# Attention heads of a decoder layer: one exponential over three PSUM banks, TensorE by groups of three score blocks

**Profile.** One profiled execution on the slowest core, in us unless ns is written; L12 is line 12 of the kernel. 1 busy time (PEld: TensorE's weight loads), 2 busy tenths in 40 slices (PEclk: granted clock), 3 DMA queues, 4 the chain that ended last, 5 costly groups with the idle time before them and its releaser, 6 DMA issues.

```text
span 637.3 us, 14134 instructions
## 1 busy us (share of the span) xinstructions
PE 561.9 (88%) x4542; PEld 306.1 (48%) x4543; DVE 370.7 (58%) x980; ACT 394.0 (62%) x556; POOL 215.6 (34%) x240
## 2 busy tenths in 40 slices
PE   3995999999999999999998999979989489999920
PEld 2442333333333333333366777658546366666610
DVE  5786565565556555555544688787364824444426
ACT  4486999999999999999943645444111023333327
POOL 4000692692079100000024242271067614444420
PEclk9997999999999999999998999999799779999975
DMA  9913333444444433433226400000022234444348
GB/s 257 382 47 70 73 69 73 74 79 77 77 76 76 74 73 73 73 73 72 59 77 193 130 3 2 1 2 1 1 74 101 91 119 129 126 120 131 111 159 279
DMA packets 53450, 60.19 MB, mean 94 GB/s; under 512 B 10625, under 2 KB 44546, under 8 KB 53410
## 3 DMA queue, kind: packets, MB, share of 16 engines
q1 hardware_dynamic: 47506, 47.24, 31.0%
q0 software_dynamic: 3792, 10.36, 4.5%
q10 hardware_dynamic: 2112, 2.10, 1.0%
HBM read 22.17 MB, written 18.61 MB: 64 GB/s over the span
## 4 chain that ended last, share of the span: by engine, by line
PE 76%; DVE 7%; POOL 6%; ACT 5%; issue 4%; DMA 1%; ACTq 0%; DVEq 0%; POOLq 0%; SPq 0%
PE ps L690 20%; PE ps L680 19%; PE ps L1054 8%; POOL x_slots L555 5%; PE ps L1069 3%; PE ps L732 2%; PE ps L897 2%; PE ps L829 2%; DVE ftmp L1680 2%; PE ps L608 2%; PE ps L699 2%; PE ps L1046 2%; PE ps L961 1%; PE ps L933 1%; PE ps L600 1%
## 5 line engine op out<-in xcount | busy, mean ns | idle before, releaser
L1536 DVE TENSOR_TENSOR ps<-ps,kstack 128x128 f32<-128x128 f32 (+3 forms) x256 | 123.8, 495 | 102.3 <-PE ps L680 102.1
L1196 ACT ACTIVATE pT<-ps 128x1024 f32<-128x1024 f32 x128 | 125.1, 1023 | 8.8 <-PE ps L680 4.7
L680 PE MATMUL ps<-qstack,kstack 96*128 96x512 bf16 x352 | 92.7, 387 | 4.1 <-issue 4.1
L690 PE MATMUL ps<-pT,vcur 128*32 128x256 f32 x1024 | 80.5, 387 | 0.0
L532 POOL TENSOR_SCALAR xn<-resid,mv,rstd 128x256 f32<-128x256 f32 x16 | 19.4, 1223 | 164.7 <-DVE rstd L1666 164.7
L1196 ACT ACTIVATE xn<-ps 128x1024 f32<-128x1024 f32 x64 | 65.5, 1023 | 8.7 <-PE ps L680 7.6
L561 POOL DMA_INDIRECT y_tok<-ftmp,dest_i x47 | 45.1, 959 | 60.8 <-DVE ftmp L1895 60.2
L1196 ACT ACTIVATE xnT<-ps 128x1024 f32<-128x1024 f32 x64 | 65.3, 1020 | 0.2
L1054 PE MATMUL ps<-parts,xnT 128*128 x188 | 54.2, 413 | 6.3 <-issue 4.4
L680 PEld LDWEIGHTS ps<-qstack,kstack 96*128 96x128 bf16 x352 | 29.0, 98 | 54.0 <-issue 15.1
L1343 ACT ACTIVATE oT<-ps 128x128 f32<-128x128 f32 x47 | 13.0, 277 | 63.5 <-PE ps L1054 63.5
(11 more groups left out here) (282 smaller groups left out, 967.0 us busy)
## 6 DMA issues: line engine op xcount, KB each, us to landing
qstack<-parts SPq DMA_DIRECT2D x132, 64.0 KB, 2.3
x_slots<-wcur SPq DMA_DIRECT2D x1, 6016.0 KB, 20.8
kT<-x_slots SPq DMA_DIRECT2D x47, 128.0 KB, 2.2
kstack<-parts SPq DMA_DIRECT2D x132, 32.0 KB, 2.0
early<-parts SPq DMA_DIRECT2D x60, 64.0 KB, 2.3
resid<-in_x_dram SPq DMA_DIRECT2D x4, 512.0 KB, 5.4
parts<-in_L_ffn_Wg_dram SPq DMA_DIRECT2D x16, 128.0 KB, 2.3
parts<-in_L_ffn_Wu_dram SPq DMA_DIRECT2D x16, 128.0 KB, 2.3
```

The costliest lines, as they stand in the source:

```text
L680: nc.tensor.matmul(ps[:, score_bank(g3, kt) + g, :], kstack[g3][:, kt * P:(kt + 1) * P], qstack[g3][:, 1 - first, 512 * g:512 * (g + 1)], ...
L690: mm = nc.tensor.matmul(ps[2 * HD * g:2 * HD * (g + 1), 6 + r, 0:256], vcur[:, r, kt, :], pT_ring[kt % 4][:, 256 * g:256 * (g + 1)], start ...
L1196: nc.scalar.activation(pT_ring[kt % 4], two_banks(score_bank(g3, kt)).rearrange("p a n -> p (a n)"), ACT.Exp, bias=-SHIFT).then_inc(s_exp, 1)
L1536: nc.vector.tensor_tensor(blk, blk, within[:, side, 4 * P - n:] if side == 0 else within[:, side, 0:n], ALU.mult)\
```

**Old kernel.**

- median of 3 runs: 638.47 us
- the profiled execution's own time: 639.08 us
- its span: 637.3 us
- TensorE busy, 60 to 320 us (inside the heads): 258.70 of 260 us
- ScalarE busy there: 244.17 us
- VectorE busy there: 149.49 us
- GpSimd busy there: 86.66 us
- granted TensorE clock there: 0.99

**Reference program.**

```python
scores = jnp.einsum('bhqd,bhkd->bhqk', qh, kh) * scale
decay = jnp.exp(-LAMBDA_DECAY * TIME_STEP * jnp.abs(idx[:, None] - idx[None, :]))
scores = scores * decay[None, None, :, :]
attn = jax.nn.softmax(scores, axis=-1)
out = jnp.einsum('bhqk,bhkd->bhqd', attn, vh)
```

**Modification.** An exponential takes three banks in place of two. The six banks are two groups of three; three tiles (six blocks) make two groups, which may hold blocks of two tiles and of two heads. TensorE makes the three scores of a group, those on a diagonal first, and then the value products of the group two before; VectorE goes by the group's diagonals. The operands' buffer is packed tighter, which makes room for four buffers of three banks. Normalising a head comes later, with the next head but one.

```diff
-        pT_ring = [pT[:, 0, :], pT[:, 1, :], xn[:].rearrange("p t d -> p (t d)"), xnT[:].rearrange("p k q -> p (k q)")]
+        apart = parts[:, 18 * S:].bitcast(F32)
+        pT_ring = [pT[:].rearrange("p a s -> p (a s)")[:, 0:3 * 512], xboth[:, 0:3 * 512], apart[:, 0:3 * 512], apart[:, 3 * 512:]]
...
+        def group_blocks(g):
+
+            a = g // 2 * 3
+            return ((a, 0), (a, 1), (a + 1, 0)) if g % 2 == 0 else ((a + 1, 1), (a + 2, 0), (a + 2, 1))
...
-            def head_scores(m, kt, g3):
-
-                after(pe, s_exp, m - 2)
-                first = kt // 4
-                for g in (first, 1 - first):
-                    nc.tensor.matmul(ps[:, score_bank(g3, kt) + g, :], kstack[g3][:, kt * P:(kt + 1) * P],
-                                     qstack[g3][:, 1 - first, 512 * g:512 * (g + 1)], start=True, stop=True).then_inc(s_fs, 1)
...
-                for g in range(4):
-                    mm = nc.tensor.matmul(ps[2 * HD * g:2 * HD * (g + 1), 6 + r, 0:256], vcur[:, r, kt, :],
-                                          pT_ring[kt % 4][:, 256 * g:256 * (g + 1)], start=(kt == 0), stop=(kt == ST - 1),
-                                          tile_position=(0, 2 * HD * g))
+            def in_order(blocks):
+
+                return sorted(range(len(blocks)), key=lambda b: not on_diagonal(*blocks[b]))
+
+            def group_scores(g, n0):
...
+                for b in in_order(blocks):
+                    l, half = blocks[b]
+                    kt, g3 = l % ST, l // ST % NSTACK
+                    nc.tensor.matmul(ps[:, 3 * (g % 2) + b, :], kstack[g3][:, kt * P:(kt + 1) * P],
+                                     qstack[g3][:, 1 - kt // 4, 512 * half:512 * (half + 1)], start=True, stop=True)\
+                        .then_inc(s_fs, 1)
+
+            def group_values(g, n0):
+
+                for b, (l, half) in enumerate(group_blocks(g)):
...
+                    for c in range(2):
+                        q = 2 * half + c
+                        mm = nc.tensor.matmul(ps[2 * HD * q:2 * HD * (q + 1), 6 + r, 0:256], vcur[:, r, kt, :],
+                                              pT_ring[g % 4][:, 512 * b + 256 * c:512 * b + 256 * (c + 1)],
+                                              start=(kt == 0), stop=(kt == ST - 1), tile_position=(0, 2 * HD * q))
                 mm.then_inc(s_pv, 1)
...
+            def group_step(g, n0, g0):
+
+                after(pe, s_exp, g0 + g - 1)
+                group_scores(g, n0)
+                if not isinstance(g0, int) or g0 + g >= 2:
+                    group_values(g - 2, n0)
...
-            def head_exps(n, g3):
...
+            def group_exp(g, l0, g0, blocks=3):
+
+                act.wait_ge(s_fs, 3 * g0 + 3 * g + blocks)
+                act.wait_ge(s_diag, l0 + diagonals(g) if blocks == 3 else l0 + g // 2 * 3 + 1)
+                after(act, s_pv, g0 + g - 3)
+                banks = ps[:, 3 * (g % 2):3 * (g % 2) + blocks, :].rearrange("p a n -> p (a n)")
+                nc.scalar.activation(pT_ring[g % 4][:, 0:blocks * 512], banks, ACT.Exp, bias=-SHIFT).then_inc(s_exp, 1)
...
+            def diagonal(g, g0, b, nth, kt):
+
+                dve.wait_ge(s_fs, 3 * g0 + 3 * g + nth + 1)
                 side = kt // 4
                 cols = slice(0, (kt + 1) * P) if side == 0 else slice((kt - 4) * P, 4 * P)
-                blk = ps[:, score_bank(g3, kt) + side, cols]
+                blk = ps[:, 3 * (g % 2) + b, cols]
```

More of the change, by code:

```diff
@@ L121, in decoder_layer @@
         rstd = sb("rstd", [P, TILES])
-        xn = sb("xn", [P, CT, D])
-        xnT = sb("xnT", [P, KD, CHUNK])
+        xboth = sb("xboth", [P, 2 * CT * D])
+        xn = xboth[:, 0:CT * D].rearrange("p (t d) -> p t d", d=D)
+        xnT = xboth[:, CT * D:].rearrange("p (k q) -> p k q", k=KD)
         att_c = sb("att_c", [P, CT, D])
@@ L135, in decoder_layer @@
         wkvT = val[:, 0:KD, :]
-        parts = sb("parts", [P, 2, 2, NPART, 2, S], BF16)
-        words = parts[:, 0, :, :, :, :].rearrange("p t c v s -> p (t c v s)").bitcast(F32)
+        parts = sb("parts", [P, 12 * 2 * S], BF16)
+        qparts = [parts[:, 9 * S * u:9 * S * u + 6 * S].rearrange("p (c v s) -> p c v s", c=NPART, v=2) for u in range(2)]
+        kparts = [parts[:, 9 * S * u + 6 * S:9 * S * (u + 1)].rearrange("p (c s) -> p c s", c=NPART) for u in range(2)]
+        words = parts[:, 0:12 * S].bitcast(F32)
         pos_i, within_i = words[:, 0:S].bitcast(I32), words[:, S:S + 2 * 512].rearrange("p (a n) -> p a n", a=2).bitcast(I32)
@@ L142, in decoder_layer @@
         diff_i = words[:, TILES * D:TILES * D + 1920].bitcast(I32)
-        spare = parts[:, 1, :, :, :, :].rearrange("p t c v s -> p (t c v s)")
+        spare = parts[:, 12 * S:]
         squares = spare[:, 0:2 * KD * T].rearrange("p (t k n) -> p t k n", t=2, k=KD)
@@ L220, in decoder_layer @@
         xt = [keys[:, 10 * TE + r * D:10 * TE + (r + 1) * D] for r in range(4)]
-        xtT = [xnT[:].rearrange("p k q -> p (k q)")[:, r * D:(r + 1) * D].rearrange("p (k q) -> p k q", k=KD) for r in range(4)]
+        xtT = [xnT.rearrange("p k q -> p (k q)")[:, r * D:(r + 1) * D].rearrange("p (k q) -> p k q", k=KD) for r in range(4)]
         hT = [oT[:, 1, r * F:(r + 1) * F] for r in range(2)]
@@ L230, in decoder_layer @@
         xe = val
-        wres = parts[:].rearrange("p u t c v s -> p (u t c v s)").bitcast(F32).rearrange("p (e n) -> p e n", n=WCOLS)
-        wflat = parts[:].rearrange("p u t c v s -> p (u t c v s)").bitcast(F32)
+        wres = parts[:].bitcast(F32).rearrange("p (e n) -> p e n", n=WCOLS)
+        wflat = parts[:].bitcast(F32)
         zeros = wcur[:].rearrange("p a n -> p (a n)")[:, KD * CHUNK:KD * CHUNK + D]
@@ L267, in decoder_layer @@
         fT = qT
-        silu = xn[:].rearrange("p t d -> p (t d)").rearrange("p (a n) -> p a n", a=2)
+        silu = xn.rearrange("p t d -> p (t d)").rearrange("p (a n) -> p a n", a=2)
         hid = [att_c[:].rearrange("p t d -> p (t d)").rearrange("p (a n) -> p a n", a=KD), oT]
@@ L320, in split @@
             src = (qT, kT)[t][:, half, b * S + cols.start:b * S + cols.stop]
-            dst = parts[:, buf, t, :, sign if t == 0 else 0, cols]
+            dst = qparts[buf][:, :, sign, cols] if t == 0 else kparts[buf][:, :, cols]
             step(nceng.tensor_tensor(tmp[:, 0, :], src, grow[sign][:, cols], ALU.mult))
@@ L331, in after, with last_group, on_diagonal, diagonals @@
                 eng.wait_ge(semaphore, count)
-        def score_bank(g, kt):
-            return 2 * ((ST * g + kt) % 3)
+        def last_group(l):
+            return l // 3 * 2 + (l % 3 > 0)
+        def group_blocks(g):
+            a = g // 2 * 3
+            return ((a, 0), (a, 1), (a + 1, 0)) if g % 2 == 0 else ((a + 1, 1), (a + 2, 0), (a + 2, 1))
+        def on_diagonal(l, half):
+            return l % ST // 4 == half
+        def diagonals(g):
+            a = g // 2 * 3
+            return a + 1 + on_diagonal(a + 1, 0) if g % 2 == 0 else a + 3
+        GROUPS = 2 * (6 * ST // 3)
+        LAST = last_group(B * H * ST - 1)
         NW = 6
@@ L383, in load_head @@
                 r = n % NSTACK
-                after(sp, s_fs, 2 * ST * (n - NSTACK + 1))
-                head = parts[j * HD:(j + 1) * HD, u % 2, :, :, :, :]
+                if n >= NSTACK:
+                    sp.wait_ge(s_fs, 3 * (last_group(ST * (n - NSTACK) + ST - 1) + 1))
+                chans = slice(j * HD, (j + 1) * HD)
                 for t in ts:
                     for row in range(NPROD):
-                        rows, part = slice(row * HD, (row + 1) * HD), head[:, t, PRODUCTS[t][row], :, :]
+                        rows, part = slice(row * HD, (row + 1) * HD), PRODUCTS[t][row]
                         if t == 0:
-                            sp.dma_start(qstack[r][rows, :, :], part).then_inc(s_stack[r], 16)
+                            sp.dma_start(qstack[r][rows, :, :], qparts[u % 2][chans, part, :, :]).then_inc(s_stack[r], 16)
                         else:
-                            sp.dma_start(kstack[r][rows, :], part[:, 0, :]).then_inc(s_stack[r], 16)
+                            sp.dma_start(kstack[r][rows, :], kparts[u % 2][chans, part, :]).then_inc(s_stack[r], 16)
             for t in range(2):
@@ new lines, in group_scores @@
+            def group_scores(g, n0):
+                blocks = [b for b in group_blocks(g) if not isinstance(n0, int) or n0 * ST + b[0] < B * H * ST]
+                for l, half in blocks:
+                    if l % ST == 0 and on_diagonal(l, half):
+                        h = l // ST
+                        pe.wait_ge(s_stack[h % NSTACK], 16 * NB * (n0 // NSTACK + h // NSTACK + 1))
+                for b in in_order(blocks):
[4 more added lines that the diff above has]
+                        .then_inc(s_fs, 1)
@@ new lines, in group_values @@
+            def group_values(g, n0):
+                for b, (l, half) in enumerate(group_blocks(g)):
```

(83 more changed lines are left out.)

**Effect.** Slower: a run takes 7.6% more time than it did.

The kernel after takes 687.54 us (685.68 to 688.20, ten runs) where the kernel before took 638.5 us (635.32 to 641.56) beside it: 1.0762 times as long, 95% interval 1.0737 to 1.0786. The change costs 49 us.

The account below looks back on a forecast made before the run. TensorE was taken to bound the heads: 171 groups of 1.73 us, 296 us against 252, give +44 us, cut to +38 for stalls let go. Forecast 676 us, 8 times in 10 between 646 and 694.

Parts of the forecast that it names:

- small discount: In the heads: small stalls that the new order lets go take a little off +44 us, leaving +38 us.
- TensorE bounds the heads before: In the heads: scores and values take TensorE 1.97 us per two tiles, 252 us for 256 tiles, with ScalarE close behind.
- The longer exponential gains nothing by itself: On ScalarE: 171 three-bank exponentials of 1.45 us take 248 us where 256 took 262; no gain, as TensorE is the bound.
- A group of three blocks still needs four waves of value products: On TensorE: six matmuls over four column tiles need four waves, half of them half empty; values again cost 1.01 us a group.
- The sum: On TensorE in the heads: 171 groups of 1.73 us take 296 us against 252, +44 us if all shows.
- The way to the other side: Value products: half-empty waves cost half, a group 1.45 us, heads about 4 us earlier, 634 us; faster by over 1%: 0.12.

**Why the prediction was right: the pace of TensorE, with a small discount that was wrong.**

- *TensorE bounds the heads before.* Right. Its scores started 1.97 us apart for two tiles, 128 pairs make 252 us, and the heads lasted 259.8 us with 31 pairs of transposes of 0.28 us among them.
- *The longer exponential gains nothing by itself.* Right. It takes 1.45 us for three banks, as estimated from a Silu over one bank and an exponential over two, and saves 8.5 us of ScalarE's work, but ScalarE was not the bound: its idle time before exponentials went from 17.7 to 72.6 us.
- *A group of three blocks still needs four waves of value products.* Right, and it is the main cause of the 49 us. The products use four column tiles of 32 columns; a block of 512 queries uses two of them. Three blocks put four records on two of the tiles and two on the others, and TensorE takes 0.99 us for the twelve records, where sixteen took 1.01 us in the order before. With the middle block's products left out, the two remaining blocks load the same two tiles and the kernel takes 686.5 us; with the last block's left out, as many records, all four tiles are used once and it takes 639.3 us. The placement of the records is worth 47 us at the same count. The Trainium skill states, under "Key Properties" of "TensorEngine Tiling (Array Packing)", that different tiles can execute weight loads and matmuls in parallel. The trace agrees: four records run at once from 202.40 us on; it shows also that records of the same tile follow each other at the full distance, some 0.22 us, whether the other tiles have work or not.
- *The sum, +44 us, less a little for stalls that the new order lets go, +38 and 676 us.* The sum was right: 171 groups at 1.74 us are 297.5 us against 252.2, +45.3. The discount was the step that failed, in its sign: no stall went away, and there was none to let go. In the kernel before TensorE was busy for 258.70 of the 260 us from 60 us on, and the missing 1.30 us lie ahead of its first score at 61.30. The heads became 50.3 us longer, and the kernel took 687.5 us. Of the 5 us over the sum, 4.1 are waits of TensorE's scores for an exponential that the kernel before did not have (eight, up to 0.7 us, with two groups of banks in place of three pairs). Some of the rest is the start: six tiles of scores and three of values were issued 6.5 us after the first score before and 8.2 us after it now, with part of these waits in it.
- *The way to the other side: a half-empty wave costs half.* It does not: with two records in every wave, the waves were as far apart as with four, 0.22 us. The 0.04 us that this way allowed beside 0.72 of scores and 0.69 of waves was too little besides: of the 1.01 us of sixteen records, four waves of 0.23 us leave 0.09, so it comes to 1.50 us a group, some 256 us for 171, and no gain even so.

No products had to be left out to get part of the time back. With the products of two groups made together, six blocks in six full waves of 24 records in 1.43 us, the kernel took 672.9 us, 14.6 less. With each block spread over all four tiles a group took 1.54 us in place of 1.74, and that kernel ended at 676.1 us. Neither came back to 638.5, and not for the same reason. With the products made together a second limit showed: with two sets of banks, the exponential, the scores into its banks and their one or two diagonals follow each other, 2.94 us for two groups where that was read (in the kernel without the last block's products), and TensorE's scores waited 21.8 us for exponentials. With each block spread over all tiles they waited 2.8 us only; there 171 groups of 1.54 us are 263 us against 252, three gaps of 3.7 us in the loop are 11.1, and the slower clock behind them is some 6 us, an estimate from the stretches behind the gaps and their granted clocks of 0.50 to 0.89. How far the limit of the banks could be moved was not tried.

**What to carry to other kernels.**

Where small outputs are packed into column tiles of the array, count waves and not matmuls. A step cost here what its busiest tile cost: 0.99 to 1.01 us with four records on it, whether 8, 12 or 16 were made in all, and 0.57 to 0.59 us with two. So a regrouping must load all tiles equally often between two changes to other work. Before an exponential or copy is made longer, ask whether its engine sets the pace; from the starts of the bounding engine's records, the price of the new order on that engine can be summed before anything is built. And look for the next limit before the first is removed: here the chain through the two sets of banks held a group at 1.47 us where it was read, so that with a third of the value products left out the kernel was no faster than the one before with all of them.

**What the runs showed of the hardware that was not expected.**

The kernel before with its value products cut in half (128 queries for each matmul in place of 256, twice as many) kept its pace, 1.98 us for two tiles against 1.97. But once for each turn of its loop over six heads but the last, four times in all, TensorE stood idle for 3.4 to 3.6 us. Behind three of these gaps it ran for some microseconds at a granted clock of 0.50 to 0.79, behind the fourth at 1.00. The kernel took 659.2 us, 20 us more. The gaps show as "issue", with no wait in the profile behind them, and came only in the two kernels that had the products cut so and with that more instructions in the loop; the kernels before and after go through loops over as many heads with half as many value records, and have none. The Trainium skill states, under "Instruction fetch mechanics" of "Runtime: NRT & Kernel Launch", that a taken branch whose target lies outside the fetched window makes the engine wait for a fetch. One gap between two turns of the longer loop agrees with that, at 3.4 to 3.8 us in the two kernels; no run here isolates it.
